# A two-layer decoder kernel: TensorE turns whole heads in the second sequence's attentions too, and the orders at both ends are new

### What does this kernel compute?

```python
x = _layernorm(x + _L0_attn_ref(x, ...))                    # stage A, scores 0: 16 heads of 16, causal
x = _layernorm(x + _L0_xattn_ref(x, ctx_2048, ctx_2048))    # stage A, scores 1: the same heads, keys and values = context
x = _layernorm(x + _L0_ffn_ref(x, ...))                     # stage M: 16 experts mix q, k, v; one causal head of 128
x = _layernorm(x + _L1_attn_ref(x, ...))                    # stage B: 16 heads, 4 of keys and values
x = _layernorm(x + _L1_xattn_ref(x, ctx_2048, ctx_2048, mask, ...))  # stages C (context side) and B: linear attention
x = _layernorm(x + _L1_ffn_ref(x, ...))                     # stage F: 704 wide, 8 experts of rank 16, the best 2
return x

# of each softmax attention, before the product with the values:
scores = scores + causal
attn = softmax(scores)          # probabilities, [query, key]; the kernel needs them turned, [key, query]
out = einsum('bhqk,bhkd->bhqd', attn, v)

# of stage C:
k = (ctx @ Wk.T + bk);  v = (ctx @ Wv.T + bv)
```

### What was edited?

Sequence 1's two attentions are turned by TensorE as sequence 0's are (`TURNED = 2`); the unread products of `IDLE_BANK` are now computed only in A0; those of `IDLE_PE` are 128 columns wide instead of 256, and there are 89 of them instead of 31. The HEAD and TAIL tables of all engines are new; the repeated period, the loads of the weights and every step's waits are as they were. In the HEAD of TensorE the step `C0 k` stands between `A0 sc0` and `A0 rT`; before, it stood behind `A1 sc0`. SyncE still issues `A1 lq` third.

```diff
 HEAD_PE = """
-A0 q@4 | A0 k@7 | A0 v@6 | A0 sc0@4102 | A0 rT@2 | A0 pv0@4 | A0 pj@0 | A0 xT@7 | A0 sc1@2013 | A0 pv1@7 | A0 oT@7
-A1 q@0 | A1 k@4 | A1 v@6 | M0 xT@3 | M0 lg@7 | A1 sc0@0436 | C0 k@5 | M0 wT@7 | C0 v@0 | M0 e.0@7 | M0 e.1 | A1 rT@4
...
+A0 q@0 | A0 k@3 | A0 v@1 | A0 sc0@1065 | C0 k@3 | A0 rT@5 | A0 pv0@4 | A0 pj@0 | A0 xT@0 | A0 sc1@2764 | A0 pv1@0
+A0 oT@6 | A1 q@0 | A1 k@1 | M0 xT@2 | M0 lg@5 | A1 v@4 | M0 wT@5 | A1 sc0@7610 | C0 v@1 | M0 e.0@4 | A1 rT@2 | M0 e.1
...
 IDLE_PE = """
-A0 pj 1 | A0 xT 4 | M0 e.0 8 | M0 qkT 1 | M0 pT 1 | M0 o.0 3 | C0 fk 1 | A2 sc0 1 | F14 b.3 1 | B15 pj 1 | B15 xT4 1
-B15 fq 1 | B15 pj4 3 | F15 xT 4
+A0 pj 2 | A0 xT 9 | A0 oT 2 | M0 xT 4 | M0 lg 1 | M0 wT 6 | C0 v 12 | M0 e.0 7 | M0 qkT 2 | M0 pT 3 | M0 ao 1
+B0 xT 2 | M1 lg 1 | M1 wT 3 | B0 sc 1 | A2 sc0 5 | M1 e.0 2 | B15 sc 1 | B15 q4 1 | B15 fq 1 | B15 nd 1 | B15 pj4 10
+F15 xT 9 | F15 r 1 | F15 l.0 2
 """
+TURNED = 2
...
-                            nc.tensor.matmul(b[:, 0:D], ident, wqkv0[:, 0, 0:D], start=True, stop=True)
+                            nc.tensor.matmul(b[:, 0:P], ident, wqkv0[:, 0, 0:P], start=True, stop=True)
...
                 def probs_turned_alone(S, step, k):
...
-                        for n in IDLE_BANK[1 if g else 0]:
+                        for n in IDLE_BANK[1 if g else 0] if S is A and S.turn == 0 else ():
...
                 def a_rep0():
-                    if A.turn == 0:
+                    if A.turn < TURNED:
                         probs_turned_alone(A, "A sc0", 0)
...
                 def a_values1():
...
-                    if A.turn == 0:
+                    if A.turn < TURNED:
                         probs_turned_alone(A, "A sc1", 1)
...
                 def probs_turned(S, k, half):
-                    alone = (S is A and S.turn == 0) or (S is B and S.turn == SEQS - 1)
+                    alone = (S is A and S.turn < TURNED) or (S is B and S.turn == SEQS - 1)
...
-                            dve.wait_ge(alone_ps, G * (k if S is A else 2) + g + 1)
+                            dve.wait_ge(alone_ps, G * (2 * S.turn + k if S is A else 2 * TURNED) + g + 1)
```

More of the change, by code:

```diff
@@ L42 @@
 HEAD_PE = """
-A0 q@4 | A0 k@7 | A0 v@6 | A0 sc0@4102 | A0 rT@2 | A0 pv0@4 | A0 pj@0 | A0 xT@7 | A0 sc1@2013 | A0 pv1@7 | A0 oT@7
-A1 q@0 | A1 k@4 | A1 v@6 | M0 xT@3 | M0 lg@7 | A1 sc0@0436 | C0 k@5 | M0 wT@7 | C0 v@0 | M0 e.0@7 | M0 e.1 | A1 rT@4
-M0 e.2 | A1 pv0@6 | M0 e.3 | A1 pj@2 | M0 e.4 | A1 xT@0 | M0 e.5 | A1 sc1@4532 | M0 e.6 | M0 e.7 | M0 qkT@1 | M0 s@3
-M0 pT@0 | M0 ao@6 | M0 o.0@2 | M0 o.1 | M0 o.2 | M0 o.3 | A1 pv1@0 | A1 oT@6 | C0 fk@2376 | B0 xT@1 | M1 xT@5
-M1 lg@4 | A2 q@6 | C0 kv@7 | M1 wT@4 | B0 q@2 | B0 v@1 | B0 k@7 | B0 sc@2743 | A2 k@5 | A2 v@7 | A2 sc0@2305
+A0 q@0 | A0 k@3 | A0 v@1 | A0 sc0@1065 | C0 k@3 | A0 rT@5 | A0 pv0@4 | A0 pj@0 | A0 xT@0 | A0 sc1@2764 | A0 pv1@0
+A0 oT@6 | A1 q@0 | A1 k@1 | M0 xT@2 | M0 lg@5 | A1 v@4 | M0 wT@5 | A1 sc0@7610 | C0 v@1 | M0 e.0@4 | A1 rT@2 | M0 e.1
+A1 pv0@5 | M0 e.2 | A1 pj@1 | M0 e.3 | A1 xT@6 | M0 e.4 | A1 sc1@7261 | M0 e.5 | M0 e.6 | M0 e.7 | M0 qkT@0
+C0 fk@4352 | M0 s@6 | M0 pT@5 | M0 ao@1 | A1 pv1@6 | M0 o.0@0 | A1 oT@5 | M0 o.1 | M0 o.2 | M0 o.3 | A2 q@5 | A2 v@2
+B0 xT@0 | M1 xT@7 | M1 lg@3 | C0 kv@1 | M1 wT@6 | B0 q@3 | B0 v@1 | B0 k@6 | B0 sc@3720 | A2 k@4 | A2 sc0@0543
 """
@@ L58 @@
 TAIL_PE = """
[L59 to L78, removed]
@@ L79 @@
-F15 b.5@5 | F15 l.1@4 | F15 l.2@6 | F15 l.3@4 | F15 l.4@3 | F15 d.0@76 | F15 d.1 | F15 d.2 | F15 l.5@4 | F15 d.3
+M13 e.0@2 | M13 e.1 | M13 e.2 | M13 e.3 | M13 e.4 | C13 k@6 | B12 rT@3 | B12 pv@1 | M13 e.5 | B12 pj@3 | C13 v@4
+A14 rT@5 | M13 e.6 | B12 xT4@4 | M13 e.7 | B12 q4@3 | A14 pv0@5 | B12 fq@3670 | M13 qkT@1 | A14 pj@4 | M13 s@1
+C13 fk@7206 | B12 nd@53 | M13 pT@7 | A14 xT@1 | M13 ao@6 | A14 sc1@0462 | B12 pj4@1 | M13 o.0@7 | M13 o.1 | F12 xT@3
+F12 r@21 | M13 o.2 | M13 o.3 | F12 rT@2 | F12 b.0@3 | F12 b.1@5 | F12 l.0@3 | F12 l.1@4 | C13 kv@5 | F12 b.2@6
@@ new lines @@
+B13 xT@7 | F12 l.2@0 | F12 b.3@1 | B13 q@7 | A14 pv1@6 | B13 v@3 | A14 oT@4 | B13 k@6 | B13 sc@5206 | A15 q@4
+M14 xT@5 | F12 b.4@7 | M14 lg@0 | F12 l.3@5 | F12 l.4@0 | F12 d.0@36 | F12 d.1 | M14 wT@1 | F12 d.2 | F12 b.5@7
+A15 v@1 | F12 l.5@0 | A15 k@7 | F12 d.3 | F12 d.4 | F12 d.5 | A15 sc0@5402 | F12 z | M14 e.0@7 | M14 e.1 | M14 e.2
+M14 e.3 | M14 e.4 | B13 rT@0 | B13 pv@4 | M14 e.5 | M14 e.6 | A15 rT@2 | M14 e.7 | B13 pj@1 | M14 qkT@0 | A15 pv0@4
+M14 s@7 | A15 pj@4 | M14 pT@2 | B13 xT4@5 | B13 q4@2 | C14 k@3 | B13 fq@6512 | A15 xT@0 | C14 v@7 | A15 sc1@1654
@@ new lines @@
+M14 ao@0 | B13 nd@16 | M14 o.0@2 | M14 o.1 | B13 pj4@1 | M14 o.2 | C14 fk@5346 | M14 o.3 | F13 xT@7 | C14 kv@5
+F13 b.0@0 | F13 b.1@6 | F13 r@37 | A15 pv1@4 | C15 k@1 | B14 xT@6 | A15 oT@5 | B14 q@3 | B14 v@4 | B14 k@2 | F13 rT@6
+B14 sc@2530 | F13 b.2@6 | F13 l.0@7 | F13 l.1@2 | F13 b.3@5 | M15 xT@4 | F13 l.2@6 | C15 v@3 | M15 lg@4 | F13 d.0@76
+F13 l.3@2 | F13 d.1 | F13 d.2 | M15 wT@0 | F13 b.4@3 | F13 b.5@4 | F13 l.4@0 | F13 l.5@2 | F13 d.3 | F13 d.4 | F13 d.5
+F13 z | M15 e.0@5 | M15 e.1 | M15 e.2 | M15 e.3 | M15 e.4 | B14 rT@3 | B14 pv@4 | C15 fk@1736 | M15 e.5 | B14 pj@1
@@ new lines @@
+M15 e.6 | M15 e.7 | M15 qkT@6 | B14 xT4@1 | M15 s@3 | B14 q4@2 | M15 pT@5 | M15 ao@3 | B14 fq@1407 | B14 nd@54
+M15 o.0@3 | M15 o.1 | B14 pj4@0 | M15 o.2 | M15 o.3 | F14 xT@0 | C15 kv@6 | F14 r@51 | F14 b.0@5 | B15 xT@4
+F14 b.1@3 | F14 b.2@0 | B15 q@3 | F14 rT@0 | B15 v@5 | B15 k@7 | B15 sc@3704 | F14 l.0@6 | F14 l.1@3 | F14 l.2@7
+F14 l.3@2 | F14 b.3@1 | F14 b.4@7 | F14 d.0@65 | F14 d.1 | F14 d.2 | F14 l.4@0 | F14 b.5@7 | B15 rT@1 | B15 pv@2
+F14 l.5@1 | B15 pj@2 | F14 d.3 | F14 d.4 | F14 d.5 | B15 xT4@3 | B15 q4@1 | F14 z | B15 fq@7431 | B15 nd@64
@@ L80 @@
+B15 pj4@2 | F15 xT@0 | F15 r@52 | F15 b.0@3 | F15 b.1@7 | F15 b.2@4 | F15 b.3@0 | F15 rT@6 | F15 b.4@1 | F15 l.0@6
+F15 l.1@2 | F15 l.2@6 | F15 l.3@2 | F15 b.5@5 | F15 l.4@3 | F15 d.0@74 | F15 d.1 | F15 d.2 | F15 l.5@1 | F15 d.3
 F15 d.4 | F15 d.5 | F15 z
@@ L83 @@
 A0 q | A0 k | A0 ex0.0 | A0 ex0.1 | A0 ex0.2 | A0 ex0.3 | A0 rc | A0 qx | A0 ex1.0 | A0 ex1.1 | A0 ex1.2 | A0 ex1.3
[L84 to L87, removed]
+A0 oc | A1 q | M0 sq | M0 xc | M0 gx | A1 k | M0 wt | A1 ex0.0 | A1 ex0.1 | A1 ex0.2 | A1 ex0.3 | A1 rc | A1 qx
+A1 ex1.0 | A1 ex1.1 | C0 k | A1 ex1.2 | M0 qc | M0 qkc | C0 fr.0 | C0 fr.1 | C0 fr.2 | C0 fr.3 | M0 ex | M0 pc
+A1 ex1.3 | M0 ac | A1 oc | A2 q | M1 sq | M1 xc | B0 xc | M1 gx | M1 wt | B0 qs | B0 k | A2 k | B0 ex.0 | B0 ex.1
+B0 ex.2 | B0 ex.3 | A2 ex0.0 | A2 ex0.1 | B0 rc | A2 ex0.2 | A2 ex0.3
 """
@@ L96 @@
 TAIL_ACT = """
[L97 to L111, removed]
+C13 k | B12 xc4 | A14 rc | M13 qc | B12 q4 | B12 fr.0 | B12 fr.1 | B12 fr.2 | M13 qkc | B12 fr.3 | C13 fr.0 | C13 fr.1
@@ new lines @@
+M13 ex | C13 fr.2 | C13 fr.3 | M13 pc | M13 ac | A14 qx | A14 ex1.0 | F12 xc | A14 ex1.1 | F12 rx | A14 ex1.2
+A14 ex1.3 | F12 rc | F12 b.0 | F12 b.1 | F12 b.2 | B13 xc | B13 qs | A14 oc | B13 k | F12 s.0 | M14 sq | M14 xc
+F12 s.1 | A15 q | F12 s.2 | M14 gx | F12 b.3 | F12 b.4 | M14 wt | F12 s.3 | F12 b.5 | F12 s.4 | F12 s.5 | A15 k
+B13 ex.0 | B13 ex.1 | B13 ex.2 | B13 ex.3 | A15 ex0.0 | A15 ex0.1 | A15 ex0.2 | A15 ex0.3 | A15 rc | B13 rc | M14 qc
+M14 qkc | M14 ex | M14 pc | B13 xc4 | B13 q4 | B13 fr.0 | B13 fr.1 | B13 fr.2 | A15 qx | M14 ac | B13 fr.3 | C14 k
@@ new lines @@
+A15 ex1.0 | A15 ex1.1 | A15 ex1.2 | A15 ex1.3 | C14 fr.0 | F12 nm | C14 fr.1 | C14 fr.2 | C14 fr.3 | F13 xc | F13 b.0
+F13 b.1 | F13 rx | A15 oc | B14 xc | B14 qs | B14 k | F13 rc | M15 sq | F13 b.2 | F13 s.0 | F13 s.1 | M15 xc | F13 s.2
+M15 gx | F13 b.3 | M15 wt | F13 s.3 | F13 b.4 | F13 b.5 | F13 s.4 | F13 s.5 | B14 ex.0 | B14 ex.1 | C15 k | B14 ex.2
+B14 ex.3 | B14 rc | C15 fr.0 | C15 fr.1 | C15 fr.2 | C15 fr.3 | M15 qc | M15 qkc | B14 xc4 | M15 ex | M15 pc | B14 q4
+M15 ac | B14 fr.0 | B14 fr.1 | B14 fr.2 | B14 fr.3 | F13 nm | F14 xc | F14 rx | B15 xc | F14 b.0 | F14 b.1 | F14 b.2
@@ L112 @@
+B15 qs | F14 rc | B15 k | F14 s.0 | F14 s.1 | F14 s.2 | B15 ex.0 | F14 b.3 | F14 b.4 | B15 ex.1 | B15 ex.2 | B15 ex.3
+F14 b.5 | F14 s.3 | B15 rc | F14 s.4 | F14 s.5 | B15 xc4 | B15 q4 | B15 fr.0 | B15 fr.1 | B15 fr.2 | B15 fr.3 | F14 nm
+F15 xc | F15 rx | F15 rc | F15 b.0 | F15 b.1 | F15 b.2 | F15 s.0 | F15 s.1 | F15 s.2 | F15 b.3 | F15 b.4 | F15 s.3
+F15 b.5 | F15 s.4 | F15 s.5 | F15 nm
 """
 HEAD_DVE = """
-A0 xt | A0 va | A0 ct | A0 mk0.0 | A0 mx0.0 | A0 mk0.1 | A0 mx0.1 | A0 mk0.2 | A0 mk0.3 | A0 mx0.2 | A0 mx0.3 | A1 ct
@@ L115 @@
[L115 to L119, removed]
@@ L120 @@
-B0 mk.2 | B0 mk.3 | A2 va | B0 mx.0 | B0 mx.1 | B0 mx.2 | A2 mk0.0 | B0 mx.3
+A0 xt | A0 va | A0 ct | A0 mk0.0 | A0 mx0.0 | A0 mk0.1 | A0 mx0.1 | A0 mk0.2 | A0 mx0.2 | A0 mk0.3 | A0 mx0.3 | A1 xt
+A1 ct | A0 tp0.0 | A0 rr0 | A0 tp0.1 | A0 on | A0 y0 | A0 nm0 | A0 mk1.0 | A0 mx1.0 | A0 mk1.1 | A0 mx1.1 | A0 mk1.2
+A0 mk1.3 | A0 mx1.2 | A0 mx1.3 | A0 tp1.0 | A0 tp1.1 | A0 rr1 | A0 y1 | A0 nm1 | M0 rt | A1 mk0.0 | A1 mk0.1
```

(51 more changed lines are left out.)

14 lines of the change are left out of this document (7 added, 7 removed).

### What did one profiled run look like?

The page is one execution under the profiler, slowest core; times in us unless marked ns, Lnnn a source line. Parts: engine busy times, 40 slices in busy tenths (PEclk is TensorE's granted clock), DMA queues, the critical chain, the costliest instruction groups (busy, mean ns, idle before and its releaser), DMA issues.

```text
span 1255.0 us, 25914 instructions
## 1 busy us (share of the span) xinstructions
PE 1198.4 (95%) x9330; PEld 909.9 (73%) x9330; DVE 983.8 (78%) x2211; ACT 688.5 (55%) x2527; POOL 463.1 (37%) x613
## 2 busy tenths in 40 slices
...
DMA packets 70975, 44.78 MB, mean 36 GB/s; under 512 B 48064, under 2 KB 60352, under 8 KB 70848
## 3 DMA queue, kind: packets, MB, share of 16 engines
...
## 4 chain that ended last, share of the span: by engine, by line
PE 55%; DVE 31%; ACT 6%; issue 5%; POOL 2%; DMA 1%; SPq 0%; DVEq 0%; ACTq 0%; POOLq 0%
DVE probsT L1279 13%; PE ps L605 7%; PE ps L744 6%; PE ps L901 6%; PE ps L611 5%; PE ps L911 5%; DVE a_nmax L1259 4%; DVE a_probs L1253 4%; PE ps L926 4%; ACT a_probs L999 3%; PE ps L621 3%; PE ps L929 3%; PE ps L596 2%; PE ps L772 2%; PE ps L642 2%
## 5 line engine op out<-in xcount | busy, mean ns | idle before, releaser
L744 PE MATMUL ps<-wmoe,m_wx 128*128 128x384 f32 x1024 | 342.9, 488 | 3.0 <-issue 2.1
L744 PEld LDWEIGHTS ps<-wmoe,m_wx 128*128 128x128 f32 x1024 | 191.5, 190 | 127.9 <-issue 5.5
L1188 POOL TENSOR_TENSOR m_wx<-m_wbc,m_xT 128x512 f32<-128x512 f32 x128 | 162.0, 1270 | 184.5 <-PE ps L744 151.3
L999 ACT ACTIVATE a_probs<-a_probs,a_nmax 128x128 f32<-128x128 f32 x512 | 197.8, 388 | 58.8 <-DVE a_nmax L1259 57.4
L1279 DVE STREAM_TRANSPOSE probsT<-a_probs 32x512 f32<-32x512 f32 x300 | 210.3, 701 | 8.1 <-ACT a_probs L999 3.9
L1210 POOL TENSOR_TENSOR f_gu<-f_gu 128x384 f32<-128x384 f32 x96 | 93.4, 998 | 120.5 <-ACT f_gu L1093 120.4
L772 PE MATMUL ps<-wmo,m_wbc 128*128 128x256 f32 x512 | 117.1, 382 | 0.0
L1279 DVE STREAM_TRANSPOSE probsT<-b_probs 32x512 f32<-32x512 f32 x150 | 105.2, 701 | 2.1
L772 PEld LDWEIGHTS ps<-wmo,m_wbc 128*128 128x128 f32 x512 | 96.2, 190 | 14.4 <-POOL m_wbc L1195 0.2
L999 ACT ACTIVATE b_probs<-b_probs,b_nmax 128x128 f32<-128x128 f32 x256 | 98.8, 387 | 1.3 <-DVE b_nmax L1259 1.1
L1253 DVE TENSOR_TENSOR a_probs<-ps,mask 128x512 f32<-128x512 f32 x128 | 83.5, 674 | 17.4 <-PE ps L621 17.4
...
## 6 DMA issues: line engine op xcount, KB each, us to landing
...
a_xin<-in_x SPq DMA_DIRECT2D x16, 128.0 KB, 2.3
a_cx<-in_ctx SPq DMA_DIRECT2D x16, 128.0 KB, 2.3
wmo<-in_moe_o SPq DMA_DIRECT2D x1, 2048.0 KB, 21.1
out<-f_res SPq DMA_DIRECT2D x16, 128.0 KB, 1.7
```

The lines of the kernel that those rows point to most:

```text
L744: mm = nc.tensor.matmul(b[:, 0:3 * H0], M.wx[:, n % RING, j * P:(j + 1) * P], wmoe[:, c, G * g + j, :], start=(n == 0 and j == 0), stop=(n ...
L999: a = nc.scalar.activation(p, p, ACT.Exp, bias=S.nmax[:, 4 * j + n:4 * j + n + 1], accum_out=S.rsum[:, h:h + 1])
L1188: nc.gpsimd.tensor_tensor(M.wx[:, n % RING, :].rearrange("p (j t) -> p j t", j=G), M.wbc[:, g, :].rearrange("p (j t) -> p j t", j=G), M.xT ...
```

### How fast was the old version?

| | |
|---|---|
| measured, median of 3 | 1255.17 us |
| the profiled execution | 1256.77 us, span 1255.0 us |
| TensorE busy | 1198.4 us, 95% |
| VectorE busy | 983.8 us, 78% |
| TensorE busy, 0 to 50 / 50 to 100 / 100 to 125 us | 39.0 / 44.4 / 21.2 us |
| granted clock there | 0.90 / 0.97 / 0.73 |
| TensorE busy, 200 to 1160 us | 941.4 of 960 us, clock 1.00 |
| TensorE busy, 1160 to 1255 us | 78.3 of 95 us |
| unread products, 0 to 150 us (L592, L631) | 11.3 and 13.5 us of TensorE |

### What was expected?

TensorE, in list order in the head and busy 941 of 960 us in the unchanged period, was taken to set the time, so head losses stay in the total: 1255 + 34 - 13 = 1276 us, range 1263 to 1288.

### Did it help?

Run time went up by 2.7%.

The changed kernel takes 1289.93 us, the median of 4 runs (1287.8 to 1291.19), against 1255.99 us of the kernel before in its 4 runs (1254.55 to 1257.68). The ratio is 1.0266, with a 95% interval of 1.025 to 1.0281: 34 us slower. The profiled executions took 1287.8 and 1256.77 us, so the traces show 31.0 us of it.

A forecast was written before the change was run, and what follows sets the result against it.

The forecast's parts named there:

- The main cause: Head, TensorE: C0 k, moved early, waits for seven context loads; the head loses about 34 us.
- The wait itself: Head: TensorE stops at about 13 us, goes on at 46, and turns sequence 0's heads from 48.
- the sum of gains, 13 us: Head and tail: attention turning 6 us, C0 k's old place 1.2, clock 3 and tail 3, together 13 us.
- Turning sequence 1's attentions on TensorE: Head: each of two attentions trades 7.0 us of transposes for 2.7 us of copies; 6 us gained for both.
- The unread products: Head, 100 to 125 us: more unread products may raise TensorE's clock from 0.73 and give back 3 us.
- The tail: Tail, 78 us busy of 95: may gain 3 us by its order and by B15's dropped products.
- The 1.2 us of the step's old place: Head: C0 k's 1.2 us leave their old place, counted as a gain.
- The way to the other side: Head: C0 k's wait ends much earlier or hides behind other waits; about 1243 us; chance of over 0.2% faster 0.05.

### Why the direction was right and the size was not

**The main cause was foreseen, and it is nearly the whole loss.** In the new order of TensorE the projection of the context side's keys (C0 k) stands behind the first scores of sequence 0 and waits there for seven weight loads that are issued behind 8 MB of MoE weights. TensorE stood 30.5 us, and the kernel took 1289.93 us instead of 1255.99. Moving this one step in the kernel before made it 1291.18 us, a ratio of 1.0265, the same as the whole change (1.0266); putting it back in the changed kernel gave 1258.46 us (1.0017); and issuing the seven loads first, with the step left early, cut the wait to 8.5 us and the time to 1267.51 us. Nothing ran on TensorE in the gap, as everything else stood behind the waiting step in its list, and the later part, where TensorE is busy 941 of 960 us, could not make it up. The Trainium skill, in "PSUM — Partial Sum Buffer", section "Engine vs sequencer instructions", says that matmuls start and complete in program order; the trace agrees for the start, as the 10 unread instructions behind C0 k, which need none of the context weights, began only at 45.77 us, after it.

**The wait itself was sized well.** The prediction had TensorE stop at 13 us, go on at 46 and turn the heads from 48, 34 us late. It stopped at 13.4, went on at 43.9 and turned from 45.8, 31.9 us late: the last load landed 6.6 us after its issue at 37.3, not 8.5. That the predicted 34 us for this step equal the 34 us of the measured total is chance: the step cost some 2 us less than that, and the rest of the change cost 2 where it was to gain 13.

**The step that failed is the sum of gains, 13 us, set against the 34.** The prediction counted 6 us for the turning of sequence 1's attentions, 1.2 for the step that left its old place, 3 for the clock and 3 for the tail. All of the change without the misplaced step came to a loss of about 2 us (1258.46 us, ratio 1.0017). So the total was predicted at 1276 us, and the range ended at 1288, just below the 1289.93 measured. By terms:

- *Turning sequence 1's attentions on TensorE was to save 6 us.* Made alone in the kernel before, it cost 0.49% (0.33 to 0.66%), 4 to 8 us, and the stretch from sequence 0's first MoE product to sequence 1's grew by 4.9 us. The prediction replaced 14.0 us of VectorE's transposes by 5.4 of its copies and counted 6 of the 8.6 us, and it had no term for the transposes that TensorE now computes. While sequence 1's attentions run, TensorE computes sequence 0's MoE products with gaps of under 1 us, so TensorE's own list sets the time, and VectorE's transposes ran beside it. The change put 1.91 us an attention, and one wait of 1.33 us for the copies, into that list, and took work off an engine that then waited. The Trainium skill, "VectorE: DVE Perf Modes", section "Rules for kernel authors", advises TensorE for a 128x128 transpose if PSUM is a good place for the result. Here, where TensorE had other work in that time, it made the kernel slower by 0.49%, and the measurement decides.
- *The unread products were to give back 3 us of clock between 100 and 125 us.* The changed kernel took 14.1 us from sequence 1's gate logits to its first MoE product (142.07 to 156.18), where the kernel before had taken 17.1 (106.02 to 123.12). But part of that is work moved ahead: two projections of sequence 2, 2 us, now stand before it. With the misplaced step put back, leaving out the 14 unread products of that part lowered the clock from 0.86 to 0.80 between 100 and 125 us, and the kernel took 1255.62 us against 1258.46: they gave back no time, and whether they cost some is within the noise.
- *The tail was to gain 3 us.* With the tail changed alone the kernel gained 1.2 us (ratio 0.9987, 0.9975 to 0.9999).
- *The 1.2 us of the step's old place.* No run shows them by themselves; the new waits of the next point stand in the same stretch.
- *What was not in the sum: new waits.* Behind sequence 1's first scores 12 unread products wait 3.44 us for a bank and then run 5.49 us at the lower clock ahead of the MoE products; from sequence 1's query projection to the first MoE product of sequence 0 the changed kernel took 20.5 us where the kernel before had taken 15.0. With the misplaced step put back, the same stretch took 17.9 us (44.20 to 62.07) in one execution and 19.5 (44.91 to 64.41) in another, still 2.9 to 4.5 more than before.

**The way to the other side did not come.** The prediction's rival was that the wait of C0 k ends much earlier, or hides behind waits that the head has anyway, so that only the gains are left and the time is 1243 us. The wait lasted 30.5 us and was hidden by nothing; and with the step put back there were no gains either.

How the remaining 2 us divide stays open: the turning alone cost 4 to 8 us and the tail gained about 1, so by these sizes the other orders and unread products of the head brought some of it back, but they were not run one by one.
